# Two transformer layers on one core: written orders for the ends of the second layer, a memory product without its zeros, wide GpSimd operations in four pieces

## The chip, the cores and the metric

One core of one Trainium2 chip runs the whole program. The metric is the time of one execution on the device in microseconds (us). The engines are TensorE (PE in the profile; its weight loads are PEld), VectorE (DVE), ScalarE (ACT), GpSimd (POOL) and SyncE (SP), which here issues most transfers.

## What is computed

Eight batches of 512 tokens of width 256 go through two layers. Each layer normalises its input with a shift and a scale per batch, adds gated attention, normalises again and adds a gated mixture of experts. Layer 0 has causal attention and 64 experts, six for each token. Layer 1, which most of the change is about, is this:

```
q, k, v = x @ Wq.T, x @ Wk.T, x @ Wv.T               # q: 4 queries x 8 heads x 8; k, v: 8 heads x 8
probs   = softmax(scale * q . k)                     # no mask
a_dot   = probs @ v
s       = elu(q) seen as (tokens, 4, 64)
a_mem   = (s @ memory) / (s @ memory_norm)           # memory 64 x 64, memory_norm 64 x 1
out     = a_dot * (1 - w) + a_mem * w                # w = sigmoid(memory_weight)

scores  = sigmoid(x @ router_w.T); sc = scores + e_bias
3 of 8 groups by their two best, then 4 of 32 experts; weights sum to 2.5
each expert takes its first 160 tokens: silu(x Wg) * (x Wu) @ Wd
shared  = (silu(x @ sg.T) * (x @ su.T)) @ sd.T       # for every token
```

## The kernel before

The program is a row of blocks, each with one instruction list for every engine, and the engines wait for each other by semaphores: `setup`, `layer_zero` (attention and routing), `experts_any`, `layer_one` (attention and routing), `experts_capped`, `add_up`. A block begins when the one before has ended on all engines.

**`setup`** loads constants. ACT's queue loads the weight of the memory (`wmem`) and then `memr` in sixteen transfers (L169 to L172): `memory` and `memory_norm` four times along a diagonal in rows 128 x (4 x 65), twice for the two halves of q's 256 columns; the rest is zero. Behind them ACT does one exponential (L175), and VectorE begins its copies (L205) when that and TensorE's transposes (L236) are there.

**`layer_one`** works in units, a batch and a head: 64 units, each with four tiles of 128 queries. A unit's scores are made twice: TensorE multiplies q and k (L2143, into `side`), VectorE takes the maximum of every row (L1896), SP stores the maxima as extra rows of q, and the second product (L2155, into `st`) goes to ScalarE's exponential; then probabilities times v (L2163, into `pv`). q, k and v are split into bf16 parts and go through memory (`q_stack`, `k_stack`, `v_blocks`); `load_unit` on SP brings a unit back (L1545 to L1547).

Beside these units runs `side_work(p, t)`: 32 ticks for each batch, on every engine the same ticks in the same order. It prepares the next batch and ends the last one:
- GpSimd gathers six expert rows for each of four tiles of a batch (24 gathers, L1645) and VectorE sums them with weights (L1918, L1921). GpSimd gates them (L1679), adds the base (L1681), and takes the root (L1650) behind VectorE's statistics; ScalarE normalises (L1779), TensorE transposes (L2182) and projects to q, k and v (L2187); GpSimd and ScalarE make the bf16 parts, SP stores them (L1584 to L1588); the memory product follows elu (L2068).
- For a finished batch GpSimd adds both attentions (L1707, already four operations), gates (L1713), adds to the residual (L1717); after statistics and transposes TensorE makes router logits and the shared network; VectorE chooses experts (`choose`) and gives places (`place`, to L2041); GpSimd writes the expert rows (L1726, L1732), scatters them to the experts (16 scatters, L1671) and adds the shared rows (L1700).

All side products of TensorE go through one bank, `misc`; `take_bank` waits until the engine that reads it has finished the tile before. The first batch's preparation (p = -2, -1) has no units to run beside, nor has the last batch's end (p = 8, 9): there the ticks run alone, in the common order. GpSimd begins the block with memsets and index rows (L1616 to L1628). `prepare()` fills the experts' rows in memory.

**`layer_zero`** has the same form with its own lines; its wide GpSimd operations are L567, L594, L600, L607 and L610. VectorE's expert choice (L833 to L946) writes the indices (`gidx`) for its scatters (L560), and its scores wait for the maxima of L783. The memory product before:

```python
wide(misc[:, 0:260], lambda cc: elu[:, cc, i * P:(i + 1) * P],
     lambda cc: mem.memr[:, cc].rearrange("p j n -> p (j n)")).then_inc(a_mps, 1)
```

Of the kernel before, what the change touches and what calls it, by code (L numbers as in the profile page):

```python
# [6 lines left out]
F32 = mybir.dt.float32  # L7
# [6 lines left out]
P = 128  # L14
# [39 lines left out]
def setup(nc, mem, A):  # L54
# [18 lines left out]
    mem.memr = sb("memr", [P, CC, 4, 65], F32)  # L73
# [10 lines left out]
    with ExitStack() as c:  # L84
# [25 lines left out]
        def _(sp):  # L110
# [10 lines left out]
            sp.wait_ge(loaded, 16 * (10 + 16 + 16))  # L121
# [25 lines left out]
        def _(s):  # L147
# [117 lines left out]
def layer_zero(nc, mem):  # L265
# [20 lines left out]
    with ExitStack() as c:  # L286
# [243 lines left out]
        def _(pool):  # L530
# [34 lines left out]
            def add_shared(z):  # L565
                pool.wait_ge(g_gated, QB * z + QB)
                TT(xb[:, z % 2], xb[:, z % 2], gated[:, :, :], ALU.add).then_inc(base_ok, 1)  # L567

            def side_work(p, t):
# [19 lines left out]
                if live(b):  # L589
                    if t == 8:  # L590
                        pool.wait_ge(finished, G * (b + 1))
                        pool.wait_ge(gates_ld, 16 * (b + 1))
                        rows = att[:, :, :, :].rearrange("p g i n -> p i g n")
                        TT(rows, rows, gates[:, 0, :].rearrange("p (g n) -> p g n", g=G).unsqueeze(1).to_broadcast([P, QB, G, 4 * D]),  # L594
                           ALU.mult).then_inc(c_att, 1)
                    if t == 10:
                        pool.wait_ge(c_att, b + 1)
                        pool.wait_ge(xb_ld[b % 2], 16 * (b // 2 + 1))
                        rows = xb[:, b % 2].rearrange("p i (g n) -> p i g n", g=G)
                        TT(rows, rows, att[:, :, :, :].rearrange("p g i n -> p i g n"), ALU.add).then_inc(c_x1, 1)  # L600
                    if t == 15:
                        root(1, b, c_var, c_rstd)
                    if t == 20:
# [3 lines left out]
                        TT(hb[:, b % 2], xn_c[:, :, :], gates[:, 2, :].unsqueeze(1).to_broadcast([P, QB, C]), ALU.mult).then_inc(c_hrow, 1)  # L607
                    if t == 22:
                        pool.wait_ge(c_hrow, 2 * b + 1)
                        TT(hb[:, b % 2], hb[:, b % 2], gates[:, 1, :].unsqueeze(1).to_broadcast([P, QB, C]), ALU.add).then_inc(c_hrow, 1)  # L610
# [794 lines left out]
def layer_one(nc, mem):  # L1405
# [15 lines left out]
    q_units = q_stack.rearrange("r b (g d h t) s -> t r (b g) d h s", d=D, t=RT, h=HS)  # L1421
    k_units = k_stack.rearrange("r b (g d) s -> r (b g) d s", d=D)
    v_units = mem.v_blocks[1].rearrange("b g p i w -> (b g) p (i w)")
    with ExitStack() as c:
# [3 lines left out]
        def sem(n):  # L1428
# [14 lines left out]
        wq = sb("wq", [P, CC, C])  # L1443
# [61 lines left out]
        init, cleared, filled, wq_ok, vset, own, pown = (  # L1505
            sem(n) for n in ("init", "cleared", "filled", "wq", "vset", "own", "pown"))
# [1019 lines left out]
```

## Time and profile before

| | us |
|---|---|
| median of 3 runs (lowest, highest) | 2791.12 (2788.31, 2795.64) |
| profiled execution, its whole time | 2789.84 |
| its span, first to last instruction | 2788.0 |
| busy in the span: PE, PEld | 2005.4, 978.7 |
| busy in the span: DVE, ACT, POOL | 1846.9, 1293.1, 1170.4 |
| mean granted clock of TensorE | 0.863 |

The granted clock is a share of full speed: 1.0 is 2.4 GHz, 0.5 is 1.2 GHz, and a mean between them is a mixture. In the span the stages are: setup to 51.2; layer 0's loop to 847 and its end to 947; its experts to 1268; layer 1's first batch to 1361; the first units beside the fill to 1470; the loop to 2495; its end to 2598; its experts to 2730; the last addition to 2788. A busy share over the span mixes these, so the rows are read stage by stage. In the names, `_l` stands at tiles of the layers; times of rows are us from the first instruction.

### The profile page before, as it was taken

Reading aid. Unit: us, or ns where it says so; the run is one execution under the profiler, and the core shown is the slowest. Engines: PE = TensorE matmul, PEld = TensorE weight load, DVE = VectorE, ACT = ScalarE, POOL = GpSimd, SP = SyncE. Lnnn points to the kernel's source line nnn. Section 1 sums busy time; section 2 is a strip of 40 time slices with the busy share of each in tenths; the row PEclk is TensorE's granted clock in tenths of the full one; section 3 lists DMA queues with packets and bytes.
Section 4 is the critical chain, followed back from the end, with each engine's and each line's share of the span. In section 5 each row is a group of like instructions: output and inputs, shape, how many; then the busy total and the mean of one; then the engine's idle time right before and its main releaser. Section 6 shows DMA issues by size and latency. Waiting matters only on the chain. (4 is left out here: it accounts for less than half of the span.)

```text
span 2788.0 us, 41511 instructions
## 1 busy us (share of the span) xinstructions
PE 2005.4 (72%) x12156; PEld 978.7 (35%) x12157; DVE 1846.9 (66%) x4102; ACT 1293.1 (46%) x2828; POOL 1170.4 (42%) x1200
## 2 busy tenths in 40 slices
PE   4567777778775499991458788788888888873780
PEld 1233444444443388881112222222222222221450
DVE  3346778777768355552447888888888887853564
ACT  0244444435342266661136766566666666650230
POOL 1212446544455300004443546565565644435480
PEclk7688898899897799995569999999999899986795
DMA  3355554543227576772373223222222212100688
GB/s 104 105 154 175 170 178 156 172 153 99 83 80 228 154 217 217 217 218 88 98 264 85 71 73 94 83 79 76 72 81 70 82 40 60 46 17 9 165 173 261
DMA packets 352588, 346.42 MB, mean 124 GB/s; under 512 B 93356, under 2 KB 321827, under 8 KB 352410
## 3 DMA queue, kind: packets, MB, share of 16 engines
q1 hardware_dynamic: 296746, 231.97, 28.3%
q0 software_dynamic: 43264, 107.56, 12.8%
q10 hardware_dynamic: 12400, 4.74, 0.6%
q8 instruction: 84, 1.38, 0.2%
q14 instruction: 94, 0.77, 0.1%
HBM read 176.64 MB, written 182.50 MB: 129 GB/s over the span
## 5 line engine op out<-in xcount | busy, mean ns | idle before, releaser
L1896 DVE TENSOR_REDUCE negmax_l<-side_l 128x1 f32<-128x512 f32 x1024 | 673.5, 682 | 190.7 <-PE side_l L2143 187.7
L1854 ACT ACTIVATE pt_l<-st_l 128x512 f32<-128x512 f32 x1024 | 552.0, 595 | 315.9 <-PE st_l L2155 309.9
L2143 PE MATMUL side_l<-ks_l,qs_l 48*128 48x512 bf16 x1024 | 358.8, 416 | 89.7 <-DVE negmax_l L1896 71.8
L2155 PE MATMUL st_l<-qs_l,ks_l 51*128 51x512 bf16 x1024 | 342.0, 412 | 74.2 <-DMA qs_l<-mparts_l 65.5
L783 DVE TENSOR_REDUCE negmax_l<-side_l 128x1 f32<-128x384 f32 (+3 forms) x512 | 241.0, 483 | 184.1 <-PE side_l L1111 180.3
L742 ACT ACTIVATE wall<-st_l 128x256 f32<-128x256 f32 (+3 forms) x512 | 200.3, 435 | 260.6 <-PE st_l L1124 250.4
L2163 PE MATMUL pv_l<-pt_l,vb_l 128*32 128x512 f32 x2048 | 298.6, 657 | 12.2 <-ACT oT_l L1764 10.5
L560 POOL DMA_INDIRECT xs_d<-hb_l,gidx x192 | 196.5, 1023 | 96.8 <-issue 56.1
L1110 PE MATMUL side_l<-wall 96*128 96x384 bf16 (+3 forms) x512 | 167.0, 329 | 95.2 <-DVE negmax_l L783 72.7
L1645 POOL DMA_INDIRECT yk_l<-ys_d,gidx x192 | 190.7, 993 | 45.0 <-issue 41.1
L2143 PEld LDWEIGHTS side_l<-ks_l,qs_l 48*128 48x128 bf16 x1024 | 75.2, 96 | 380.0 <-DVE negmax_l L1896 251.0
L1123 PE MATMUL st_l<-wall 99*128 99x256 bf16 (+3 forms) x512 | 168.0, 331 | 49.3 <-DMA wall<-mparts_l 43.1
L1657 POOL TENSOR_TENSOR mrest_l<-mcopy_l,mparts_l 16x128 f32<-16x128 f32 x64 | 28.3, 442 | 400.4 <-ACT mcopy_l L1774 400.0
L1360 DVE COPY xT_e<-ps_x_e 128x512 f32<-128x512 f32 x128 | 82.6, 687 | 161.0 <-PE ps_x_e L1317 161.0
L1671 POOL DMA_INDIRECT xs_d<-hb_l,sidx_l x128 | 130.1, 1016 | 49.2 <-issue 37.1
L1336 PE MATMUL ps_h_e<-xT_e,wr_e 128*128 128x128 f32 x1024 | 130.4, 281 | 12.7 <-issue 11.2
L1617 POOL MEMSET ks_l<- 128x512 bf16 x4 | 1.9, 524 | 327.5 <-POOLq L2471 327.5
L1336 PEld LDWEIGHTS ps_h_e<-xT_e,wr_e 128*128 128x128 f32 x1024 | 120.2, 193 | 35.9 <-issue 35.5
L1157 PE MATMUL misc_l<-wall 128*128 128x256 f32 (+1 forms) x320 | 107.9, 482 | 28.7 <-DVE mrest_l L794 13.0
L1384 ACT ACTIVATE wr_e<-wall 128x256 f32 x256 | 85.5, 404 | 87.3 <-issue 44.5
L1349 PE MATMUL ps_y_e<-wall,aT_e 128*128 x512 | 121.3, 380 | 0.3 <-ACT aT_e L1399 0.3
L1111 PE MATMUL side_l<-mask_q,identb 128*128 128x128 bf16 x512 | 121.0, 237 | 0.0
(357 smaller groups left out, 4022.5 us busy)
## 6 DMA issues: line engine op xcount, KB each, us to landing
xs_d<-zrow_l POOLq DMA_DIRECT2D x32, 1024.0 KB, 6.0
xin_e<-xs_d SPq DMA_DIRECT2D x64, 512.0 KB, 4.4
ys_d<-y_e SPq DMA_DIRECT2D x64, 512.0 KB, 3.2
wall<-q_stack SPq DMA_DIRECT2D x32, 384.0 KB
qs_l<-q_stack SPq DMA_DIRECT2D x128, 96.0 KB
acc_d<-hb_l POOLq DMA_DIRECT2D x2, 4608.0 KB
wall<-in_L_ffn_w_experts SPq DMA_DIRECT2D x8, 1024.0 KB, 9.6
base_d<-xb_l SPq DMA_DIRECT2D x16, 512.0 KB, 3.3
```

Source lines behind the costliest of these rows:

```text
L560: g.indirect_dma_start(out=mem.xs_d[0:SLOTS[0] + 1, :], out_offset=bass.IndirectOffsetOnAxis(ap=mem.gidx[:, z * QB + n // K, n % K:n % K + ...
L742: act(pt[:, s % 2, j, lo_:hi_], st[:, (g * 4 + j) % 3, lo_:hi_], ACT.Exp, scale=scale).then_inc(exp_done, 1)
L783: V.tensor_reduce(negmax[:, u % 2, j, s:s + 1], side[:, n % 3, 0:(s + 1) * P], axis=AX.X, op=ALU.max, negate=True).then_inc(items, 1)
L1110: mm(side[:, n % 3, 0:w_], qs[k][0:RD, j, s * P:(s + 1) * P], ks[k][0:RD, 0:w_], start=True, stop=False)
L1123: mm(st[:, n % 3, lo_:hi_], ks[k][0:KR, s * P:(s + 1) * P], qs[k][0:KR, j, lo_:hi_], start=True, stop=False)
L1336: op = mm(ps_h[:, h, q, :], wr[:, k, 2 * h + q, cc * P:(cc + 1) * P], xT[:, 2 * h + q, cc * P:(cc + 1) * P], start=(cc == 0), stop=(cc == ...
L1645: g.indirect_dma_start(out=yk[:, r, :], out_offset=None, in_=mem.ys_d[0:SLOTS[0] + 1, :], in_offset=bass.IndirectOffsetOnAxis(ap=mem.gidx[ ...
L1854: act(pt[:, s % 2, ORDER[o], :], st[:, (g * 4 + o) % 3, :], ACT.Exp, scale=scale).then_inc(exp_done, 1)
L1896: V.tensor_reduce(negmax[:, u % 2, max_col(j), s:s + 1], side[:, n % 3, :], axis=AX.X, op=ALU.max, negate=True).then_inc(items, 1)
L2143: mm(side[:, n % 3, :], qs[k][r:r + RD, h, s * P:(s + 1) * P], ks[k][r:r + RD, :], start=True, stop=True).then_inc(mx_done, 1)
L2155: mm(st[:, n % 3, :], ks[k][r:r + KR, s * P:(s + 1) * P], qs[k][r:r + KR, h, :], start=True, stop=True).then_inc(st_done, 1)
L2163: last = mm(pv[32 * j:32 * j + VW, :], vb[k][:, s, :], pt[:, s % 2, j, :], start=(s == 0), stop=(s == QB - 1))
```

## The change

- `memr` is 128 x (2 x 65): two copies on a diagonal, four transfers. The memory product is two matmuls of 130 columns, one for each half of q, instead of two of 260 that add up; this holds for all eight batches.
- q's weight is used in its own column order, so its permuted copy `wq` (two VectorE copies) goes. `q_stack` is laid out the other way: a store writes to every second row, a load reads 48 runs of 2 KB instead of 96 of 1 KB.
- First batch: GpSimd begins with one small memset and the 24 gathers; the other memsets (`clear`) stand behind the root. VectorE gates, adds the base and takes statistics tile by tile, normalises itself and makes the bf16 remainders, the minimum and elu. TensorE's transposes, projections, V and memory products go to banks of their own (`st`, `side`, `misc`, `pv`). SP stores each part when it is there (`store_first`). TensorE waits for the copies, V and the memory products before its first scores.
- Last batch: VectorE and GpSimd share the four tiles of the residual sum; one power is the root, VectorE normalises; TensorE makes logits and all shared projections into separate banks; VectorE does `choose` and `place` without a break and then the shared network's steps; GpSimd's order is shared rows of batch 6, sums, two scatters of batch 6, root, two scatters, expert rows, twelve scatters, sixteen scatters of batch 7, shared rows of batch 7.
- The GpSimd operations on [128, 1024] (five lines in layer 0, eight in layer 1) are four operations on 256 columns each; one is shown.

```diff
-        for cc in range(CC):
-            for j in range(4):
-                q(mem.memr[j:j + 125:4, cc, j, 0:64], A["L1_attn_memory"][32 * cc:32 * cc + 32, :]).then_inc(loaded, 16)
-                q(mem.memr[j:j + 125:4, cc, j, 64:65], A["L1_attn_memory_norm"][32 * cc:32 * cc + 32, :]).then_inc(loaded, 16)
+        for j in range(2):
+            q(mem.memr[64 * j:64 * j + 64, j, 0:64], A["L1_attn_memory"]).then_inc(loaded, 16)
+            q(mem.memr[64 * j:64 * j + 64, j, 64:65], A["L1_attn_memory_norm"]).then_inc(loaded, 16)
...
-            TT(xb[:, z % 2], xb[:, z % 2], gated[:, :, :], ALU.add).then_inc(base_ok, 1)
+            for i in range(QB):
+                last = TT(xb[:, z % 2, i], xb[:, z % 2, i], gated[:, i], ALU.add)
+            last.then_inc(base_ok, 1)
...
-q_units = q_stack.rearrange("r b (g d h t) s -> t r (b g) d h s", d=D, t=RT, h=HS)
+q_units = q_stack.rearrange("r b (t g d h) s -> t r b g d h s", d=D, t=RT, h=HS)
+q_rows = q_stack.rearrange("r b (q h) s -> h r b q s", h=HS)
...
     @block.sync
+        def store_first():
+            for q, done in enumerate((a_p0, a_p1, a_p2)):
+                for m in range(CC):
+                    sp.wait_ge(done, m + 1)
+                    for _, r0, step, n in [run for run in a1["q_runs"] if run[0] == q]:
+                        dst = q_rows[m][r0:r0 + step * (n - 1) + 1:step, 0].rearrange("r q s -> q r s")
+                        sp.dma_start(dst, parts[:, m, q, :].unsqueeze(1).to_broadcast([P, n, S])).then_inc(stored, 16)
+                sp.wait_ge(done, 3)
+                for _, r0, step, n in [run for run in a1["k_runs"] if run[0] == q]:
+                    dst = k_stack[r0:r0 + step * (n - 1) + 1:step, 0].rearrange("r q s -> q r s")
+                    sp.dma_start(dst, parts[0:GD, 2, q, :].unsqueeze(1).to_broadcast([GD, n, S])).then_inc(stored, 16)
+                if q == 1:
+                    sp.wait_ge(a_v, 1)
+                    sp.dma_start(mem.v_blocks[1][0].rearrange("g p i w -> p i g w"), vs[:, :, :, :]).then_inc(stored, 16)
         load_base(0)
-        for p in (-2, -1):
-            for t in range(TICKS):
-                side_work(p, t)
+        load_base(1)
+        store_first()
...
     @block.gpsimd
+        def sum_rows(b, i):
+            return TT(t4[:, i, :].rearrange("p (j g d) -> p j g d", j=4, g=G),
+                      att[:, b % 2, :, i, :].rearrange("p g (j d) -> p j g d", j=4),
+                      amem[:, b % 2, i, :].rearrange("p (j g d) -> p j g d", j=4, g=G), ALU.add)
+        def last_rows(b):
+            pool.wait_ge(finished, G * (b + 1))
+            pool.wait_ge(a_mem, QB * (b + 1))
+            pool.wait_ge(c_ld, 16 * (b + 1))
+            pool.wait_ge(base_st[b % 2], 16 * (b // 2))
+            for i in range(QB // 2, QB):
+                do(sum_rows(b, i))
+                do(TT(t4[:, i], t4[:, i], gates[:, 0, :], ALU.mult))
+                TT(xb[:, b % 2, i], x[:, b % 3, i], t4[:, i], ALU.add).then_inc(tail_x1, 1)
...
+        g.memset(half[:, :], -0.5).then_inc(cleared, 1)
+        for i in range(QB * K0):
+            gather(i)
+        pool.wait_ge(a_var, 1)
+        pool.wait_ge(cleared, 1)
+        TT(rstd[:, 0], mv[:, 0, :, 1], half[:, :], ALU.pow).then_inc(a_rstd, 1)
+        clear()
...
+        b, z = B - 1, B - 2
+        add_shared(z)
+        last_rows(b)
+        scatter(z, 0, 2)
+        pool.wait_ge(c_var, b + 1)
+        TT(rstd[:, 1], mv[:, 1, :, 1], half[:, :], ALU.pow).then_inc(c_rstd, 1)
+        scatter(z, 2, 2)
+        expert_rows(b)
+        shift_rows(b)
+        scatter(z, 4, QB * K - 4)
+        scatter(b, 0, QB * K)
+        add_shared(b)
...
     @block.scalar
+        def first_batch():
+            projected(0)
+            projected(1)
+            second_part(0)
+            projected(2)
+            second_part(1)
+            second_part(2)
+            wait(a_vps, 1)
+            wait(vset, 1 + G)
+            act(vs[:, :, :, 0:D], st[:, 2, 0:QB * GD].rearrange("p (i g d) -> p i g d", g=G, d=D), ACT.Identity,
...
     @block.vector
+        def first_batch():
+            wait(base_ld, 32)
+            for i in range(QB):
+                for k in range(K0):
+                    add(i * K0 + k)
+                wait(added, (i + 1) * K0)
+                mark(TT(acc[:, 0, i], acc[:, 0, i], gate0[:, :], ALU.mult))
+                settled()
+                op = TT(x[:, 0, i], acc[:, 0, i], base_in[:, i], ALU.add)
+                if i < QB - 1:
+                    mark(op)
+                    settled()
+                else:
...
+            TS(mv[:, 0, :, 1], mv[:, 0, :, 1], EPS, None, ALU.add).then_inc(a_var, 1)
+            wait(a_rstd, 1)
+            for i in range(QB):
+                op = TS(xn[:, 0, i], x[:, 0, i], mv[:, 0, i, 0:1], rstd[:, 0, i:i + 1], ALU.subtract, ALU.mult)
+            op.then_inc(a_xn, 1)
...
+            for i in range(QB // 2):
+                mark(TT(t4[:, i, :].rearrange("p (j g d) -> p j g d", j=4, g=G),
+                        att[:, b % 2, :, i, :].rearrange("p g (j d) -> p j g d", j=4),
+                        amem[:, b % 2, i, :].rearrange("p (j g d) -> p j g d", j=4, g=G), ALU.add))
+                settled()
+                mark(TT(t4[:, i], t4[:, i], gates[:, 0, :], ALU.mult))
+                settled()
+                mark(TT(xb[:, b % 2, i], x[:, b % 3, i], t4[:, i], ALU.add))
+                settled()
+            for _ in placing:
...
+            for _ in choose(b):
+                settled()
+            for _ in place(b):
+                settled()
+            for h in range(2):
+                wait(g_th, 2 * b + h + 1)
+                STT(out=th[:, h, :], in0=th[:, h, :], scalar=1.0, in1=side[:, h, :], op0=ALU.add, op1=ALU.mult).then_inc(g_t, 1)
+                wait(g_ups, 2 * b + h + 1)
+                wait(g_t, 2 * b + h + 1)
+                STT(out=hid[:, h, :], in0=(side[:, 2], st[:, 0])[h], scalar=0.5, in1=th[:, h, :], op0=ALU.mult, op1=ALU.mult).then_inc(g_hid, 1)
...
     @block.tensor
+        def memory_rows(bank, i):
+            for h in range(HS):
+                last = mm(bank[:, h * 130:(h + 1) * 130], elu[:, h, i * P:(i + 1) * P], mem.memr[:, :, :].rearrange("p j n -> p (j n)"), start=True, stop=True)
+            return last
...
+        def first_batch():
+            wait(a_xn, 1)
+            for cc in range(CC):
+                turn_to(st[:, cc], 0, cc, a_turn)
+            wait(a_h, 2)
+            for m in range(CC):
+                wide(side[:, m, :], lambda cc: mem.named["wqT"][:, cc, m * P:(m + 1) * P], lambda cc: hT[:, 0, cc, :]).then_inc(a_proj, 1)
+            wide(side[0:GD, 2, :], lambda cc: mem.named["wkT"][:, cc, :], lambda cc: hT[:, 0, cc, :]).then_inc(a_proj, 1)
+            for i in range(QB):
+                last = wide(st[:, 2, i * GD:(i + 1) * GD], lambda cc: hT[:, 0, cc, i * P:(i + 1) * P], lambda cc: mem.named["wvT"][:, cc, :])
+            last.then_inc(a_vps, 1)
+            wait(a_elu, 1)
+            for i in range(QB):
+                memory_rows((misc, pv, st[:, 0], st[:, 1])[i], i).then_inc(a_mps, 1)
+            bank_free[0] = (a_mem, QB)
+            wait(a_full, 3)
+            wait(a_v, 1)
+            wait(a_mem, QB)
...
+            last.then_inc(c_lps, 1)
+            for h in range(2):
+                wide(side[:, h, :], lambda cc: mem.named["sgT"][:, cc, h * P:(h + 1) * P], lambda cc: hT[:, 1, cc, :]).then_inc(g_gps, 1)
+            for h in range(2):
+                wide((side[:, 2], st[:, 0])[h], lambda cc: mem.named["suT"][:, cc, h * P:(h + 1) * P], lambda cc: hT[:, 1, cc, :]).then_inc(g_ups, 1)
+            take_bank(d_slot, b + 1)
+            wait(d_picked, b + 1)
+            for i in range(QB):
+                mm(misc[:, i * E:(i + 1) * E], mem.before[:, :], selb[:, i, :], start=True, stop=False)
+                last = mm(misc[:, i * E:(i + 1) * E], mem.onesb[:, :], cs[:, b % 2, i, :], start=False, stop=True)
+            last.then_inc(d_cnt, 1)
+            wait(g_hid, 2 * b + 2)
+            wait(evac, U)
```

## Rows read from the trace of the kernel before

**Rows 1.** windows by stage: busy us (and instructions) of PE, PEld, DVE, ACT, POOL; clock, DMA

```profile
51.20:847.00 795.80, 579.71 (x4036) 312.55 (x4036) 532.06 (x1433) 340.22 (x767) 338.33 (x326) 0.86 0.44 139
...
1268.00:1361.00 93.00, 19.94 (x52) 10.31 (x52) 20.50 (x53) 10.38 (x17) 54.59 (x59) 0.56 0.33 93
...
1470.00:2495.00 1025.00, 849.61 (x4990) 263.83 (x4990) 847.04 (x1790) 665.30 (x1334) 521.60 (x576) 0.94 0.24 69
...
2495.00:2598.00 103.00, 21.66 (x64) 11.76 (x64) 26.03 (x82) 5.10 (x9) 47.67 (x45) 0.62 0.05 12
```

**Rows 2.** waits of the whole span: us in total, times, longest us

```profile
PE side_l L1110 <- DVE negmax_l L783: 72.7, 46, 3.3
...
PE side_l L2143 <- DVE negmax_l L1896: 71.8, 148, 4.3
```

**Rows 3.** timeline of setup: start, length, engine, line, operation, [idle before <- releaser]

```profile
35.50 2.73 PE L236 MATMUL pst_s<-ident,mod 8*128 8x8 f32 x24 [8.15 <-DVE tmp_s L202]
...
42.25 0.62 ACTq L172 DMA_DIRECT2D memr<-in_L_attn_memory_norm  x1
...
43.22 0.15 DVE L205 TENSOR_SCALAR wmem<-wmem 128x1 f32<-128x1 f32 x1 [7.78 <-ACT wmem L175]
```

**Rows 4.** timeline of layer 1's start, all engines

```profile
1274.03 1.04 POOL L1645 DMA_INDIRECT yk_l<-ys_d,gidx  x1 [0.27 <-POOL hb_l L1628]
...
1305.64 0.49 DVE L1921 SCALAR_TENSOR_TENSOR acc_l<-yk_l,wk,acc_l 128x256 f32<-128x256 f32 x1 [0.68 <-DMA yk_l<-ys_d,gidx]
...
1313.96 1.04 POOL L1650 TENSOR_TENSOR rstd_l<-mv_l,half_l 128x4 f32<-128x4 f32 x1 [3.00 <-DVE mv_l L1931]
...
1321.83 3.42 PE L2187 MATMUL misc_l<-hT_l,wq_l 128*128 128x512 f32 x4 [0.96 <-ACT hT_l L1784]
...
1331.23 2.00 PE L2187 MATMUL misc_l<-wvT,hT_l 128*128 128x64 f32 x16 [0.68 <-ACT full_l L1805]
...
1340.21 4.60 SPq L1584 DMA_DIRECT2D q_stack<-parts_l  x6
...
1347.51 0.61 SPq L1588 DMA_DIRECT2D v_blocks<-vs_l  x1
...
1355.06 0.86 SPq L1545 DMA_DIRECT2D qs_l<-q_stack  x1
...
1361.02 1.03 PE L2143 MATMUL side_l<-ks_l,qs_l 48*128 48x512 bf16 x3 [10.71 <-DMA vb_l<-v_blocks]
```

**Rows 5.** timeline inside the second layer's loop

```profile
2114.95 2.37 POOL L1681 TENSOR_TENSOR x_l<-acc_l,base_in_l 128x1024 f32<-128x1024 f32 x1
...
2115.44 2.03 DVE L2018 TENSOR_TENSOR fits_l<-fits_l,selb_l 128x128 f32<-128x128 f32 x1
...
2118.14 0.39 PE L2143 MATMUL side_l<-ks_l,qs_l 48*128 48x512 bf16 x1 [1.42 <-DVE negmax_l L1896]
```

**Rows 6.** groups by line: count, busy us, mean ns, idle before and releaser

```profile
L1921 DVE SCALAR_TENSOR_TENSOR acc_l<-yk_l,wk,acc_l 128x256 f32<-128x256 f32 x160 | 102.9, 643 | 21.7 <-DMA yk_l<-ys_d,gidx 21.4
...
L1707 POOL TENSOR_TENSOR t_l<-att_l,amem_l 128x256 f32<-128x256 f32 x32 | 22.6, 745 | 0.1
```

**Rows 7.** one line's instructions: ns least/median/most, first and last start us

```profile
L925 DVE TENSOR_TENSOR shift_l<-ranks_l,limit_l x8: 425/2547/2549, 302.1 to 899.2; 128x256 f32<-128x256 f32 x8
```

**Rows 8.** timeline of GpSimd behind layer 0's loop

```profile
905.99 0.99 POOL L560 DMA_INDIRECT xs_d<-hb_l,gidx  x1 [3.74 <-DVE gidx L938]
```

**Rows 9.** timeline of TensorE in layer 1's loop

```profile
1777.15 1.14 PE L2187 MATMUL misc_l<-memr,elu_l 128*128 128x260 f32 x4
```

**Rows 10.** timeline of layer 1's end

```profile
2539.55 3.78 PE L2187 MATMUL misc_l<-hT_l,sgT 128*128 128x512 f32 x4 [6.80 <-DVE th_l L2077]
...
2562.92 0.99 POOL L1671 DMA_INDIRECT xs_d<-hb_l,sidx_l  x1 [4.21 <-DVE hb_l L2041]
...
2582.18 0.98 POOL L1671 DMA_INDIRECT xs_d<-hb_l,sidx_l  x1 [0.30 <-issue]
...
2593.48 0.38 SPq L2326 DMA_DIRECT2D wgu_e<-in_L_ffn_W_gate  x1
```

More of the change, by code:

```diff
@@ L1659, in split, with scatter @@
                 TT(mparts[:, u % 2, 2, :], mrest[:, :], mparts[:, u % 2, 1, :], ALU.subtract).then_inc(m_split, 1)
+            def scatter(z, first, count):
+                if first == 0:
+                    pool.wait_ge(d_w, z + 1)
+                    pool.wait_ge(d_listed, z + 1)
+                    pool.wait_ge(c_hrow, 2 * z + 2)
+                for n in range(first, first + count):
+                    tile, k = n // K, n % K
+                    g.indirect_dma_start(out=mem.xs1_d[0:SLOT1 + 1, :],
+                                         out_offset=bass.IndirectOffsetOnAxis(ap=sidx[:, z % 2, tile, k:k + 1], axis=0),
+                                         in_=hb[:, z % 2, tile, :], in_offset=None,
+                                         bounds_check=SLOT1, oob_is_err=False).then_inc(sent[z % 2], 16)
@@ new lines, in add_shared, with expert_rows @@
+            def add_shared(z):
+                pool.wait_ge(g_gated, 2 * z + 2)
+                for i in range(QB):
+                    last = TT(xb[:, z % 2, i], xb[:, z % 2, i], gated[:, i], ALU.add)
+                last.then_inc(base_ok, 1)
+            def expert_rows(b):
+                pool.wait_ge(c_xn, b + 1)
+                if b == 0:
+                    pool.wait_ge(filled, 16 * (SLOT1 // (4 * P) + NSUM))
+                if b >= 2:
+                    pool.wait_ge(sent[b % 2], 16 * QB * K * (b // 2))
+                for i in range(QB):
+                    last = TT(hb[:, b % 2, i, 0:C], xn[:, 1, i], gates[:, 2, :], ALU.mult)
+                last.then_inc(c_hrow, 1)
+                g.iota(hb[:, b % 2, :, ID_COL].bitcast(I32), pattern=[[P, QB]], base=b * S, channel_multiplier=1).then_inc(pown, 1)
+                do.n += 1
@@ L1712, in side_work @@
                         pool.wait_ge(c_sum, b + 1)
-                        do(TT(t4[:, :, :], t4[:, :, :], gates[:, 0, :].unsqueeze(1).to_broadcast([P, QB, C]), ALU.mult))
+                        for i in range(QB):
+                            last = TT(t4[:, i], t4[:, i], gates[:, 0, :], ALU.mult)
+                        do(last)
                     if t == 10:
@@ L1860, in _ @@
             evacuate(U - 1)
-            for p in (B, B + 1):
-                for t in range(TICKS):
-                    side_work(p, t)
+            last_batch(B - 1)
         @block.vector
@@ L2101, in _ @@
+            first_batch()
+            wait(cleared, 9)
             for n in range(32):
@@ L2114, in _ @@
                         next(work)
-            work = side_work(B)
-            for j in range(4):
-                next(work)
-            finish(U - 1)
-            for _ in work:
-                pass
-            for _ in side_work(B + 1):
-                pass
+            last_batch(B - 1)
         @block.tensor
```

267 lines of the change are left out of this document (175 added, 92 removed).

## Prediction

> **What bounds the kernel now.** I read the windows by stage first. The kernel is a row of stages, and a saving is worth what its own stage makes of it. What stands out is that the two attention loops are full: in the second layer's loop TensorE is busy 849.6 of 1025 us, VectorE 847.0, GpSimd 521.6, the clock granted at 0.94; in the first layer's loop the same engines have 579.7, 532.1 and 338.3 of 796 us [rows 1]. The 93 us ahead of the second loop and the 103 us behind it are the opposite: TensorE works 19.9 and 21.7 us, nobody is busy for more than 55, the clock is 0.56 and 0.62 [rows 1]. Those two stretches are one chain of single steps, so there a removed step returns its whole time. In the loops the waits decide: TensorE stood 72.7 us for VectorE's maxima in layer 0 and 71.8 us in layer 1 [rows 2]. GpSimd has room in both loops. Then I read the timelines of setup, of the two ends of layer 1, and of a few wide GpSimd operations.
>
> **Setup (four loads of `memr` for sixteen): -4.9 us.** The sixteen loads stand in ACT's queue and the last one, issued at 42.25 for 0.62, is what VectorE waits 7.78 us for (through ACT's exponential, which is queued behind them) until 43.22 [rows 3]. Twelve fewer at some 0.65 are 7.8 us. But VectorE's next work needs TensorE's transposes too, which end at 35.50 + 2.73 = 38.23 [rows 3]. So the start goes from 43.22 to about 38.35: -4.9. Bounds 4 to 5.5.
>
> **First batch of layer 1: -26 us.** Before, the order is: memsets, the first gather at 1274.03, the last weighted sum at 1305.64, gate, base, statistics, root, normalisation, the first projection at 1321.83, then projections, their bf16 parts and V in turns through one bank (V at 1331.23), the stores from 1340.21, V's store issued last at 1347.51, the first load at 1355.06 when V's store had landed, the first score matmul at 1361.02 [rows 4]. After:
> - The memsets go behind the gathers, which start at about 1268.6 instead of 1274.03 and keep their pitch (24 of them, the same sums behind): last sum 1300.2, -5.4.
> - From the last sum to the first projection it was 16.2 us. Now VectorE gates and adds each tile while later gathers run, so what is left is one tile of two operations of about 0.45 each, one tile of statistics 0.45, four aggregations 0.83, one addition 0.17, with hops some 3.2; one GpSimd power of 1.04 (at 1313.96 [rows 4]); four normalising operations, 1.5; eight transposes back to back with the two modulations, 3.1. Sum 9.3: projection at about 1309.6.
> - The first projection keeps its 3.42 at the lower clock, the next two 1.98 and 1.93, V 2.00 [rows 4]; into four banks they follow each other, so V is done 9.4 us after the projection's start (it was 11.4). The last third part is there at about +10.5: ACT does three copies of 0.60, three of 0.63 and three of 0.55, VectorE the subtractions between them.
> - SP issues eleven stores as their parts come, 0.6 to 0.77 each (six in 4.60 [rows 4]). The order puts V's before the last part's three; V's is issued at about +12.2 and the last at +15. V's took 7.0 us from ending its issue to the load behind it [rows 4]; so loads start at +19.3, scores 6.0 us behind (1355.06 to 1361.02): 1309.6 + 25.3 = 1334.9 instead of 1361.0, **-26**. The memory product and its reads (in the gap while stores land) lie beside this: after elu they need about 8 us, to about +20; without that cover they would cost those 8. Now the waits: TensorE waits for the memory products before its first scores, and behind that stand only scores that have no data yet.
> - Bounds: 20, if VectorE's normalisation is held by GpSimd's memsets and V lands late; 30, if the last store lands in 4 us. The loads now read 2 KB runs instead of 1 KB and the store rows are written at stride 2; no row shows that difference, I take it as nothing, and 1 us either way is in the bounds. The weight copy that is dropped lay in idle time of VectorE.
>
> **Wide GpSimd operations as four pieces.** A two-input VectorE operation whose inputs lie in SBUF stands until the GpSimd operation beside it has ended: at 2114.95 a GpSimd addition runs for 2.37, and a comparison on VectorE that starts in its middle takes 2.03 and ends with it, after which TensorE's scores come with 1.42 us of idle time [rows 5]. The group rows show how often: L1921 runs 160 times at a mean of 643 ns, where 0.49 is its time beside nothing [rows 4, 6]; L925 runs 8 times, 425 ns at the least and 2547 in the median [rows 7]. Summed over ten such groups VectorE loses about 67 us in layer 0 (26 of them after 700 us) and 36 us in the second loop. What a piece costs is in the trace, since L1707 is already four operations of 256 columns: mean 745 ns [rows 6], so four take 2.8 to 3.0 instead of 2.37. Beside these four VectorE's L1921 took 0.51 to 0.96. So the change shortens a stall of up to 2.4 us to one of at most about 0.7, at +0.5 on GpSimd, which has room.
> [...] The Trainium skill (SBUF — State Buffer, "Who interferes with whom") has the shared port locked for a whole instruction; it doesn't say who gets it between two pieces that stand back to back, so rival A is open by it.
> How much reaches the end? Only stalls that TensorE stands behind, and part of these is taken up by other waits. In the second loop both engines are at 83%, so I take a third of the 36 and a little: **-13** (4 to 20). In layer 0's loop TensorE's share is 73%, so I take a good third of the 41 before 700 us, -14.5. In its tail one chain leads: a scatter waits 3.74 us for the list of indices [rows 8], which VectorE had late because single steps there stood for 2.4 to 2.9 us behind wide operations: -5.5 (3 to 6.2). Layer 0 together **-20** (8 to 30).
>
> **Memory product: -9 us.** Four matmul records of 260 columns take 1.14 us at the upper clock [rows 9]. V's projection gives the price of narrow ones: sixteen records of 64 columns in 2.00, 0.125 each [rows 4]. Four of 130 columns would be 0.65: 0.45 to 0.5 saved on each of 28 tiles in the loop (seven batches of four), 12.7 us of TensorE's time. In a loop where TensorE is the busiest by little I let 70% through: -9 (3 to 13).
>
> **Last batch: -29.5 us.** Before, the shared network's gate projection waits 6.80 us for VectorE, which is choosing experts, and the choice in turn waits for the network's elementwise steps in the common order; the first scatter of the last batch runs at 2562.92, the last of sixteen at 2582.18 (pitch 1.285, 0.98 long), the next block's first load at 2593.48 [rows 10]. After, from the start at 2495.5:
> - Rows of four tiles in two engines: GpSimd two tiles of three pieces, 6 x 0.745 = 4.5 [rows 6], VectorE two in about 3.2 and then the old list of 2.7; statistics behind it: variance at about 2505 (two scatters stand in front of GpSimd's power, which ends at 2506); x normalised 2508, hT 2511.
> - Logits 3.6 at the lower clock and the exponential: 2515. The choice without interruption is VectorE's own work, about 10.5 to the counts and 4.3 for the places: weights at about 2530, instead of 2562.
> - GpSimd meanwhile: sixteen scatters of batch 6 (20.6), the power, eight pieces of expert rows (6): from 2501.8 to 2530. So both arrive together, scatter 7 runs from about 2531 to 2551.5, and the shared rows (2.9, which were done beside the choice before) come behind: 2554.5. The 10.3 us between the last GpSimd work and the next block's load I leave: 2564 instead of 2593.5, **-29.5**. The shared network is done on TensorE and VectorE by about 2540 beside the scatters; without that cover it would be 10 to 12 us on the path.
> - Bounds: 33, if the addition's end doesn't count; 23, if VectorE's choice is held by GpSimd pieces as it was by wide operations.
>
> **Sum.** -4.9 - 20 - 26 - 13 - 9 - 29.5 = -102.4. The profiled execution took 2789.84 (span 2788.0): 2687.4. The median of the runs is 1.3 above it: **2689**. Low ends sum to -62 (2729), high ends to -132 (2659).
>
> **The rivals.**
> - A: VectorE gets no turn between pieces that stand back to back, so the loops give nothing and pay +0.5 on the few pieces that lie on a chain, some 6 us. For it: pieces follow each other at once. Against it: the 0.51 beside L1707. Only setup, the two ends and the memory product count: 2789.84 - 69.4 + 6 = 2726, median **2728**. Chance 0.17.
> - B: the stalls return fuller: the part of VectorE's loss that TensorE stood directly behind is about 31 us in layer 0 and 22 in layer 1, which with the tail is 58 where I took 33: **2664**. Against it: waits tend to move to another engine. Chance 0.15.
> - C, the slower side: TensorE's clock. In the second loop 0.94 means about 12% of the time at the lower of its two levels (1.2 of 2.4 GHz) [rows 1]; in the emptier stretches, where the engine idled before, the grant was 0.56 and 0.62 [rows 1]. Shorter products leave TensorE with more gaps. Every percent of the loop moved to the lower level costs 10.25 x 0.83 = 8.5 us, since its work there doubles in time, so it decides from 12% more on: the cold share would have to double; at 14% more the time is **2808**. Against it: the loop shrinks by 2.2% and TensorE's work by 1.5%, so its share stays at 83%. Chance 0.04. The Trainium skill (TensorE: Matmul & The Clock Gate, "HAM oscillation") names waits between groups of matmuls as what lets the clock fall; no row here shows the loop doing so more than now.
> - D: the written orders don't do what they say, since a wait of another queue (V's store, scatter of batch 6) holds the ends as before; the ends' 55.5 us and half of the 42 from the loops stay where they are: **2765**, up to no change. Chance 0.04.
>
> **How the numbers follow.** The forecast of 2689 has 0.60. A measurement of this kernel can tell about 0.3%, 8.4 us. Faster: 0.60 + 0.17 + 0.15 + half of D = 0.94; within: 0.02; slower: 0.04. The range takes in A, B and the sums of the bounds: 2650 to 2735; C, D and the far ends are left out.
>
> **What would show it.** Right: VectorE's first copy in setup near 38.4; the first score matmul of layer 1 some 26 us earlier, counted from its block's first memset or gather; L1921's mean near 500 ns, L925's below 1 us; memory blocks of 0.65; layer 1's last stretch near 73 us, with scatter 7 directly behind scatter 6. Wrong: L1921's and L925's means as before (A), a granted clock in the loop clearly below 0.94 (C), a first load still waiting long after the last store (D).

## The result and the profile after

The changed kernel takes 2707.03 us in the median of four runs (2700.30 to 2716.82), the kernel before 2790.20 beside it: a ratio of 0.9702, with a 95% interval of 0.9668 to 0.9735. That is 83 us less, where 102 were forecast; 2707 lies inside the range. The profiled execution has a span of 2707.4, so 80.6 us less than before.

These are the windows by stage of the changed kernel, cut at the same instructions as those of before (columns as in [rows 1]):

```profile
45.56:928.37 882.81, 626.02 (x4177) 339.69 (x4177) 562.16 (x1589) 355.64 (x796) 436.82 (x503) 0.85 0.48 149
...
1245.37:1315.89 70.52, 16.24 (x52) 9.98 (x53) 31.53 (x70) 8.31 (x13) 38.67 (x47) 0.55 0.45 123
...
1425.89:2444.48 1018.59, 841.14 (x4986) 261.47 (x4978) 823.16 (x1791) 662.81 (x1333) 548.05 (x738) 0.93 0.25 70
...
2444.48:2518.17 73.69, 21.19 (x65) 13.58 (x65) 27.16 (x91) 3.02 (x5) 46.20 (x52) 0.60 0.07 19
```

Cut in the same way, before had 51.45 us of setup, 900.62 in layer 0, 92.54 in layer 1's first batch, 1024.45 in its loop and 103.04 at its end. So the 80.6 us came like this:

| stage | forecast | this execution |
|---|---|---|
| setup | -4.9 | -5.9 |
| layer 0 | -20 | -17.8 |
| first batch of layer 1 | -26 | -22.0 |
| loop of layer 1 (pieces -13, product -9) | -22 | **-5.9** |
| last batch of layer 1 | -29.5 | -29.3 |

Everything else together moved by 0.3. The third row of the windows stands against this one of before:

```profile
1471.02:2495.47 1024.45, 848.59 (x4986) 263.63 (x4978) 846.88 (x1792) 664.40 (x1333) 521.60 (x576) 0.94 0.24 69
```

VectorE works 24 us less in the loop, TensorE 7 us less, GpSimd 26 us more, and the loop is 6 us shorter. The waits inside the loop say where that went (us, times, longest), first before, then after:

```profile
PE side_l L2143 <- DVE negmax_l L1896: 56.2, 124, 2.8
...
PE st_l L2155 <- DMA qs_l<-mparts_l: 34.9, 25, 5.0
...
DVE stats_l L1926 <- POOL xb_l L1717: 11.4, 4, 2.9
```

```profile
PE side_l L2359 <- DVE negmax_l L2014: 49.4, 119, 2.1
...
PE st_l L2371 <- DMA qs_l<-mparts_l: 47.7, 31, 3.7
...
DVE stats_l L2044 <- POOL xb_l L1799: 20.4, 4, 5.1
```

TensorE waits 6.8 us less for VectorE's maxima, and 12.8 us more for the rows that these maxima become. Such a row is split into parts by GpSimd (L1682 to L1684) and sent by SP.

**Setup.** VectorE starts its copies 0.04 after TensorE's transposes end (34.56 + 2.72) and no longer behind ACT:

```profile
37.32 0.15 DVE L204 TENSOR_SCALAR wmem<-wmem 128x1 f32<-128x1 f32 x1 [2.82 <-PE pst_s L235]
```

**First batch.** In this timeline the four normalising operations take 5.54 us, because GpSimd's memsets start just ahead of them:

```profile
1277.49 0.49 DVE L2039 SCALAR_TENSOR_TENSOR acc_l<-yk_l,wk,acc_l 128x256 f32<-128x256 f32 x1 [0.87 <-DMA yk_l<-ys_d,gidx]
...
1281.07 1.91 POOL L1643 MEMSET ks_l<- 128x512 bf16 x4
...
1281.14 5.54 DVE L2240 TENSOR_SCALAR xn_l<-x_l,mv_l,rstd_l 128x256 f32<-128x256 f32 x4 [1.17 <-POOL rstd_l L1813]
...
1289.57 6.65 PE L2403 MATMUL side_l<-hT_l,wqT 128*128 128x512 f32 x8 [0.87 <-ACT hT_l L1871]
...
1309.97 0.82 SPq L1553 DMA_DIRECT2D qs_l<-q_stack  x1
...
1315.89 1.01 PE L2359 MATMUL side_l<-ks_l,qs_l 48*128 48x512 bf16 x3 [7.60 <-DMA vb_l<-v_blocks]
```

**Last batch.** GpSimd's queue is now full from the first scatter to the last addition; the experts' first product follows at 2518.17:

```profile
2452.99 1.03 POOL L1694 DMA_INDIRECT xs_d<-hb_l,sidx_l  x1 [3.15 <-DVE hb_l L2159]
...
2499.83 0.97 POOL L1694 DMA_INDIRECT xs_d<-hb_l,sidx_l  x1 [0.30 <-issue]
...
2500.82 2.76 POOL L1703 TENSOR_TENSOR xb_l<-xb_l,gated_l 128x256 f32<-128x256 f32 x4
```

### The profile page after: what moved, and what is told of

Same layout as the page of the kernel before. It is cut to its first block and busy times, and to the rows that moved or that the text cites. A ratio compares the mean times of both kernels' runs of the same rounds, so it can differ in the third digit from the quotient of the medians.

```text
span 2707.4 us, 41648 instructions
## 1 busy us (share of the span) xinstructions
PE 1992.9 (74%) x12156; PEld 980.8 (36%) x12157; DVE 1803.5 (67%) x4129; ACT 1286.1 (48%) x2820; POOL 1212.2 (45%) x1484
## 3 DMA queue, kind: packets, MB, share of 16 engines
q8 instruction: 84, 1.38, 0.2%
## 5 line engine op out<-in xcount | busy, mean ns | idle before, releaser
L1670 POOL DMA_INDIRECT yk_l<-ys_d,gidx x192 | 189.5, 987 | 45.8 <-issue 41.1
L1682 POOL TENSOR_TENSOR mrest_l<-mcopy_l,mparts_l 16x128 f32<-16x128 f32 x64 | 28.3, 443 | 379.8 <-ACT mcopy_l L1861 379.4
```

Of the source, the lines that this page charges most:

```text
L1670: g.indirect_dma_start(out=yk[:, r, :], out_offset=None, in_=mem.ys_d[0:SLOTS[0] + 1, :], in_offset=bass.IndirectOffsetOnAxis(ap=mem.gidx[ ...
```

## The experiments

All times are medians; each ratio is to the kernel before, run beside it on the same chip, with its 95% interval. Medians of different chips differ by 1 to 3 us, so kernels are compared by ratio.

**The changed kernel again.**

> The changed kernel once more, beside the others on one chip. Both theories: about 0.970 of the kernel before (2707 of 2790), with the single runs spread over some 16 us as in its first four runs (2700.3 to 2716.8), the fastest at the highest granted clock. If the clock sets the spread, time against mean clock falls on one line of about 2 us for each 0.001; if it doesn't, they scatter.

Measured 2706.67, 0.9696 (0.9673 to 0.9719). Its loop took 1023.1 in the profile, where the first execution had 1018.6, so the loop gives 1.4 to 5.9 us; VectorE's 24 us less are there again (823.3), TensorE's 7 are not (848.6). Nine runs of this kernel lie between 2696 and 2717. The slower ones mostly have the lower mean clock (2716.8 at 0.862, 2700.3 at 0.870), but at 0.862 there are also 2706.7 and 2709.4: the trend is there, a line it is not.

**Layer 1's loop with whole operations** (eight lines, one shown):

```diff
-                        for i in range(QB):
-                            last = TT(x[:, a % 3, i], acc[:, a % 2, i], base_in[:, i], ALU.add)
-                        last.then_inc(x_ok, 1)
+                        TT(x[:, a % 3], acc[:, a % 2], base_in[:, :, :], ALU.add).then_inc(x_ok, 1)
```

> The eight wide GpSimd lines of layer 1's loop are whole again; the first and the last batch, layer 0 and all else stay as changed. Forecast theory (pieces are worth 13 us in this loop, and another cause lost them): 2707 + 13 = 2720, with TensorE's wait for VectorE's maxima back up from 49 to about 56 us and its wait for the rows of maxima unchanged at about 48. Rival (freed time comes back as a wait for the rows of maxima, which GpSimd's split sends later): 2707 within 4 us, the first wait up to 56 and the second down to about 35.

Measured 2705.22, 0.9695 (0.9673 to 0.9717): no difference. Both waits moved as the rival said:

```profile
PE side_l L2357 <- DVE negmax_l L2012: 58.4, 129, 2.8
...
PE st_l L2369 <- DMA qs_l<-mparts_l: 36.4, 26, 4.6
```

**The old memory product** (with eight loads of `memr` in setup in place of four):

```diff
-                    last = mm(bank[:, h * 130:(h + 1) * 130], elu[:, h, ...], mem.memr[:, :, :]..., start=True, stop=True)
+                    last = mm(bank[:, 0:260], elu[:, h, ...], mem.memr[:, h]..., start=(h == 0), stop=(h == HS - 1))
```

> Only the memory product is as before: two matmuls of 260 columns with a zero half that add up, for all eight batches (eight loads of memr, not four). Forecast theory: 9 us slower than the changed kernel (2716), 12.7 us more TensorE time in the loop. Rival (TensorE isn't what ends the loop; its share of time at the lower clock rises when it has less to do): within 4 us of 2707, granted clock of the loop higher by 0.005 or more.

Measured 2704.27, 0.9689 (0.9670 to 0.9708): no difference either. A higher clock in the loop isn't shown (0.93, against 0.93 and 0.92), so the rival's reason isn't the one. The products lie in the sixth unit of a batch. Here is the sixth stretch (defined below) of the fourth batch, first with 260 columns, then with 130 in the second execution of the changed kernel:

```profile
1878.07:1896.02 17.95, 15.39 (x85) 4.83 (x85) 16.86 (x47) 10.51 (x21) 1.46 (x3) 1.00 0.07 22
```

```profile
1878.30:1895.87 17.57, 14.63 (x85) 4.52 (x85) 16.72 (x47) 10.40 (x21) 1.46 (x3) 1.00 0.07 23
```

VectorE is busy 16.86 of 17.95 us there. The shorter products save TensorE 0.76 us and the stretch 0.38. That holds at a clock of 1.00. In other batches the sixth stretch takes 21 to 23 us at a lower clock with VectorE no busier, so VectorE alone doesn't end it there; what the products are worth in those batches isn't shown apart.

From here on the loop is read in stretches: from the end of one unit's division on VectorE (L2024 in the changed kernel, one for each of the 64 units) to the next. Means over the third to sixth batch, in us:

| kernel | 1st | 2nd | 3rd | 4th | 5th | 6th | 7th | 8th | sum |
|---|---|---|---|---|---|---|---|---|---|
| before | 14.8 | 14.2 | 20.1 | 17.1 | 24.1 | 17.9 | 18.6 | 14.9 | 141.8 |
| changed | 13.8 | 13.5 | **24.1** | 16.7 | 21.5 | 19.6 | 18.6 | 13.5 | 141.3 |
| changed, again | 14.0 | 13.8 | 23.3 | 16.7 | 21.9 | 20.3 | 18.6 | 13.6 | 142.3 |
| layer 1 whole | 13.7 | 14.7 | 20.1 | 16.8 | 24.3 | 17.6 | 18.6 | 14.4 | 140.2 |
| maxima split earlier | 15.3 | 13.3 | 24.9 | 16.0 | 23.4 | 21.8 | 18.6 | 13.7 | 147.0 |
| two lines whole | 13.5 | 14.8 | 20.1 | 17.2 | 23.7 | 18.5 | 18.6 | 13.5 | 140.0 |
| scatters leave a gap | 14.3 | 13.4 | 19.2 | 15.7 | 24.4 | 19.2 | 18.6 | 13.5 | 138.3 |
| scatters late | 13.5 | 13.5 | **19.2** | 15.6 | **18.5** | 20.5 | 18.6 | 13.5 | 132.9 |
| late, layer 1 whole | 13.7 | 13.4 | 18.8 | 15.9 | 22.2 | 18.9 | 18.6 | 14.5 | 136.1 |

The change shortens the first, second and eighth by about 1 us each, as hoped, and lengthens the third by 4. (With layer 1 whole the first is as short, 13.7, so that one is not the pieces' doing.)

The fifth and the sixth have to be read together. These are the two in the third batch of the changed kernel's first execution, then in the fourth:

```profile
1713.91:1737.90 23.99, 19.57 (x97) 7.82 (x97) 17.40 (x37) 10.87 (x21) 16.50 (x21) 0.72 0.59 160
1737.90:1755.47 17.57, 14.63 (x85) 4.52 (x85) 16.72 (x47) 10.40 (x21) 1.46 (x3) 1.00 0.08 23
...
1855.54:1873.82 18.28, 15.29 (x97) 6.00 (x97) 16.73 (x36) 10.71 (x21) 14.85 (x20) 0.91 0.71 185
1873.82:1895.88 22.06, 16.86 (x85) 4.90 (x85) 16.89 (x47) 10.50 (x21) 1.46 (x3) 0.85 0.09 26
```

In the third batch the fifth is slow, at a clock of 0.72, and the sixth short at 1.00; in the fourth the fifth is quick, at 0.91, and the sixth slow at 0.85. The second execution alternates as well. So these means are mixtures of two forms, and the sum of the two says more: 42.0 before, 41.1 and 42.2 changed, 39.0 with late scatters. What decides between the forms isn't shown.

The timeline of the third stretch in the third batch, first before, then after, shows how:

```profile
1723.60 2.38 POOL L1713 TENSOR_TENSOR t_l<-t_l,gates_l 128x1024 f32<-128x1024 f32 x1
...
1726.97 0.42 POOL L1659 TENSOR_TENSOR mparts_l<-mrest_l,mparts_l 16x128 bf16<-16x128 f32 x1
...
1732.60 0.39 PE L2155 MATMUL st_l<-qs_l,ks_l 51*128 51x512 bf16 x2 [1.10 <-DMA qs_l<-mparts_l]
```

```profile
1669.56 3.02 POOL L1793 TENSOR_TENSOR t_l<-t_l,gates_l 128x256 f32<-128x256 f32 x4
...
1673.51 0.41 POOL L1684 TENSOR_TENSOR mparts_l<-mrest_l,mparts_l 16x128 bf16<-16x128 f32 x1
...
1679.88 0.39 PE L2371 MATMUL st_l<-qs_l,ks_l 51*128 51x512 bf16 x2 [3.63 <-DMA qs_l<-mparts_l]
```

GpSimd has a gather and a scatter in every tick here, sums, gates, splits the maxima and adds the residual one after the other. The gate takes 3.02 instead of 2.38 and the split behind it comes later; TensorE, which got to this point sooner, stands 3.63 us instead of 1.10. Then its clock falls. These windows of the changed kernel start at 1673.89, 4 us each, and the two below them stand at about the same place in the kernel before:

```profile
1673.89:1677.89 4.00, 2.30 (x5) 0.77 (x5) 0.40 (x2) 1.23 (x2) 3.52 (x6) 1.00 0.22 72
1677.89:1681.89 4.00, 2.01 (x13) 0.40 (x15) 2.51 (x6) 1.09 (x2) 3.37 (x5) 0.92 0.13 36
1681.89:1685.89 4.00, 4.00 (x12) 1.29 (x8) 2.43 (x8) 1.90 (x4) 3.09 (x3) 0.65 0.46 140
```

```profile
1731.15:1735.15 4.00, 2.90 (x18) 0.81 (x18) 2.77 (x6) 2.87 (x6) 3.23 (x4) 1.00 0.12 34
1735.15:1739.15 4.00, 3.81 (x21) 0.94 (x19) 3.86 (x12) 3.35 (x9) 3.09 (x4) 1.00 0.56 184
```

In the third window TensorE is busy for all of the 4 us, at 0.65 of its clock, with 12 instructions; the kernel before did 21 in 3.81 us at 1.00.

**The split one tick earlier:**

```diff
-                    if s == 2 and u + 1 < U:
+                    if s == 1 and u + 1 < U:
                         split(u + 1)
```

> Changed kernel with one step moved: GpSimd splits the next unit's maxima one tick earlier (ahead of the side work of the unit's second tick, not its third). In the changed kernel this step starts up to 5.9 us after its data are there, in some 26 of 58 units, since GpSimd is still at gathers, scatters and pieces, and TensorE waits 47.7 us in the loop for the rows of maxima. If that wait is what took the freed time: it falls below 30 us and the time by 8 to 15 us, to about 2695. If another wait stands right behind it: within 4 us of 2707. If GpSimd, waiting earlier for ScalarE's copy, delays its other work: slower by 3 to 10.

Measured 2727.11, 0.9779 (0.9757 to 0.9802): 20 us slower, twice the size of the third case.

```profile
PE side_l L2359 <- DVE negmax_l L2014: 81.9, 165, 4.2
...
DVE stats_l L2044 <- POOL xb_l L1799: 29.9, 7, 6.1
...
PE st_l L2371 <- DMA qs_l<-mparts_l: 18.0, 20, 2.5
```

The wait for the maxima's rows fell from 47.9 (the changed kernel's second execution) to 18.0, and the next one stood behind it. GpSimd's residual sum comes later, VectorE's statistics wait for it, in front of the maxima in VectorE's order, and TensorE waits for those. So it is not the split alone that is late, it is the whole queue of GpSimd.

**Two lines whole, the gate and the residual:**

> Changed kernel with two of layer 1's eight lines whole again, the gating and the residual sum of a finished batch (ticks 9 and 10); the other six stay in pieces. Theory: in the third unit of each batch GpSimd's chain (sum, gate, split of the maxima, residual, with a gather and a scatter in every tick) ends last; in pieces it is 1.2 us longer, TensorE stands longer for the maxima's rows, its clock falls, and the unit takes 24 us instead of 20, which eats what the pieces give in the units beside it. So: third unit back to 20 to 21 us in batches 2 to 5, first, second and last unit stay at 13.4 to 14; loop 10 to 18 us shorter, time 2690 to 2697. Rival (the loop's pace is set elsewhere, as with the products): 2706 within 4, the third unit's gain given back in the fifth and sixth.

Measured 2706.50, 0.9695 (0.9671 to 0.9719). The third stretch came back to 20.1 as expected; the gain didn't, since the second and the fifth grew. The rival's figure holds.

**Scatters with a gap, then late:**

```diff
-                if live(z) and 6 <= t < 6 + QB * K:
-                    scatter(z, t - 6, 1)
+                if live(z) and (6 <= t < 8 or 11 <= t < 9 + QB * K):
+                    scatter(z, t - 6 if t < 8 else t - 9, 1)
```

> Changed kernel, all lines in pieces, but GpSimd's scatters leave out the three ticks of that chain (8, 9, 10) and come three ticks later from tick 11 on. Same theory: 3 x 1.3 us leave the chain, so the third unit falls from 24 to 20 or below, the loop by 10 to 20 us: 2687 to 2697. Rival: the scatters only move into units four to six, whose GpSimd work is as late, and these grow by as much: 2706 within 4.

Measured 2693.13, 0.9643 (0.9618 to 0.9668): 14 us faster than the changed kernel, by the third stretch (19.2). The second kernel goes further, with `18 <= t < 16 + QB * K` and `t - 16`:

> Changed kernel, all lines in pieces; after its first two, a batch's scatters wait until tick 18, so that GpSimd has none in ticks 8 to 17 and works them off in units six to eight, where it is nearly idle (1.5 us busy of 17.6 in the sixth). Theory (GpSimd's lateness for the maxima's split makes TensorE wait, and a wait lowers its clock for the rest of the unit): beyond leaving out three ticks (2693), units four and five shrink too, by 2 to 4 us a batch: 2675 to 2688. Rival (behind the third unit another chain ends last): 2693 within 4.

Measured **2671.38**, 0.9584 (0.9554 to 0.9613): 31 us faster by the ratio (against 0.9696), more than expected. The third stretch is 4.9 us shorter than in the changed kernel, the fifth and sixth together 2.1 (the fifth fell to 18.5, the sixth took back a part). The waits of the loop:

```profile
PE side_l L2359 <- DVE negmax_l L2014: 46.4, 127, 1.3
...
PE st_l L2371 <- DMA qs_l<-mparts_l: 30.9, 32, 4.2
...
DVE stats_l L2044 <- POOL xb_l L1799: 2.7, 4, 0.7
```

No instruction was removed, and GpSimd's busy time in the loop is the same (546.2 against 548.0). The loop went from 1018.6 to 985.2.

**Late scatters with layer 1 whole, and with the old product:**

> The kernel with late scatters (2671), with layer 1's eight loop lines whole again. Theory (the pieces are worth something in this loop, but only where GpSimd's chain doesn't end last): 5 to 13 us slower, 2676 to 2684. Rival (pieces give nothing in this loop under any order): 2671 within 4.

Measured 2684.86, 0.9613 (0.9587 to 0.9638). By the ratio that is 8 us slower than in pieces, by the medians 13; the intervals overlap. The fifth and sixth stretch together take 41.1 us, in pieces 39.0. Against the same layer 1 with the scatters where they were (0.9695), late scatters still give 20 to 23 us: most of their worth doesn't need the pieces.

> The kernel with late scatters, with the old memory product of two matmuls of 260 columns. The products lie in the sixth unit of a batch, where VectorE is busy 16.9 of 17.6 to 18 us in the kernels so far. If VectorE ends that unit in any case: within 4 us of 2671. If the 12.7 us of TensorE's time counted once GpSimd no longer holds it up: 2678 to 2684.

Measured 2675.42, 0.9582 (0.9555 to 0.9609): the same as with the new product. The reason that was expected, VectorE ending the sixth unit in any case, isn't shown: with late scatters the sixth stretch takes 18.9 to 21.9 us with VectorE busy 17.0 to 17.3 of them, with the old product 18.0 to 21.3. These five runs (2666.5 to 2680.2) stand on one chip beside those with layer 1 whole (2680.7 to 2688.6): in pieces each of them is faster, by 9 us in the median.

**Layer 0 with whole operations** (five lines back):

> Changed kernel with layer 0's five wide lines whole again; layer 1 stays. Forecast theory: layer 0 (setup's end to the experts' first product) goes back from about 880 to about 900 us: 2727. Rival (as in layer 1 the pieces give nothing in the loop, and only the chain behind it counts): 2712, with the loop's part unchanged.

Measured 2731.20, 0.9790 (0.9764 to 0.9816): 25 us slower, the forecast theory. Its layer 0 took 899.5 us in the profile, 17 and 19 more than in the two profiles of the changed kernel; the rest of the 25 lies in the spread of the runs. Of the 17.8 us that the changed kernel saves in its profile, 16.1 lie in the loop (796.65 to 780.50) and 1.7 behind it.

**The memsets of the first batch later:**

```diff
-            clear()
             for i in range(10):
                 gather(QB * K0 + i)
+            clear()
```

> Changed kernel with GpSimd's memsets of the first batch moved once more, from behind the root to behind the next ten gathers. In the changed kernel VectorE's four normalising operations take 5.54 us beside these memsets, and 1.61 in the last batch where no memset runs. Theory: they fall to about 1.6, the first projection and the first scores come 3.9 us earlier, time 2703. Rival (the stores and their transfers end at the same time, whatever comes before): first scores at the same distance from the first gather (70 us), 2707 within 2.

Measured 2702.66, 0.9682 (0.9656 to 0.9708). The time alone can't tell 4 us, the profile can: 65.0 us from the block's first VectorE instruction to the first scores, and 69.5 to 70.5 in ten profiles that keep the changed order here, 68.9 in an eleventh.

```profile
1284.13 1.38 DVE L2240 TENSOR_SCALAR xn_l<-x_l,mv_l,rstd_l 128x256 f32<-128x256 f32 x4 [1.17 <-POOL rstd_l L1813]
...
1298.70 4.00 DVE L2258 TENSOR_SCALAR low_l<-full_l 128x1024 f32<-128x1024 f32 x1
```

The second line is a one-input operation that had 0.68 in the changed kernel and stands beside the moved memsets now. ScalarE and the memory product wait for it, but the first scores don't: they are released later, by the load of V.

**Three together:**

> The same, and the memsets behind the ten gathers, and in the last batch the shared rows of batch 7 added by VectorE in place of GpSimd behind its last scatter. If the parts add up: 5 us less in the first batch and 2.5 less at the end than the kernel with late scatters alone. Rival: the last block waits for the scatters' transfers anyway, so only the 5 us come.

Measured **2664.37**, 0.9552 (0.9525 to 0.9579), the fastest here: 40 us below the changed kernel by the ratios (against 0.9696), 127 below the one before. Against late scatters alone the profile shows 3.8 us less in the first batch (66.1), where 5 were expected, and 1.5 at the end (71.8), where 2.5 were.

## Why the prediction was right or wrong

- **Setup, right.** The sixteen loads were the wait and the transposes the floor: 4.95 us of the start's 5.9 are the step [rows 3]; TensorE was 0.95 ahead in this execution anyway. In the eleven profiles with this setup layer 0 begins at 45.6 to 47.1, so the saving lies between 4.4 and 5.9.
- **Layer 0, right in sum.** A two-input operation of VectorE that stood for a whole GpSimd operation now stands for a piece: L925's median of 2547 ns [rows 7] is 922 as L932. The loop gave 16.1 (14.5 forecast); the tail gave 1.7 and, in the second execution, 3.4, where 5.5 were counted: the wait of 3.74 for the list of indices [rows 8] is gone, but the scatters ahead of it begin 1.2 later behind the loop's end than before, and each addition in pieces takes 0.4 more. Rival A is out in this layer.

```profile
L932 DVE TENSOR_TENSOR shift_l<-ranks_l,limit_l x8: 426/922/927, 296.8 to 876.2; 128x256 f32<-128x256 f32 x8
...
882.24 0.99 POOL L559 DMA_INDIRECT xs_d<-hb_l,gidx  x1 [0.16 <-issue]
```

- **First batch, one term mis-sized.** The gathers and sums came within 0.4 us of the working. From the last sum to the first projection it took 12.1 us instead of 9.3 (the terms listed for this add up to 8.8), from there to the first scores 26.3 instead of 25.3. The "four normalising operations, 1.5" measured 5.54; these 4.0 more are the shortfall in the main, and without memsets beside them the whole stretch takes 65.0 us, not 70.5. It was in the bounds ("if VectorE's normalisation is held by GpSimd's memsets"). The Trainium skill (SBUF — State Buffer, "Who interferes with whom") has `tensor_scalar` among the operations that may take the port shared with GpSimd; the trace agrees, with 5.54 beside memsets and 1.38 without. I had looked for this only at two-input operations.
- **Loop of layer 1, wrong.** The failed step is "a third of the 36 and a little: -13" together with "I let 70% through: -9". Both asked how much TensorE waits for VectorE [rows 2] and treated GpSimd as idle at half its time. Undone one by one, neither is worth anything. The pieces make the second and eighth stretch shorter and the third longer, where GpSimd's queue ends last. "+0.5 on GpSimd, which has room" was the wrong sentence: over the loop it has room, in ticks 8 to 17 it has too little. VectorE did get 21 of its 36 us back (844.0 busy in the loop with layer 1 whole, 823.2 in pieces), but TensorE's wait for the maxima fell by 7 to 13 only, and its wait for the rows of maxima rose by 13. The product's term was too large from its start: a block takes 0.71 us at the upper clock, not 0.65, and a batch of them saved TensorE 0.76 us where 12.7 over seven batches were counted; where the clock is 1.00, VectorE ends that stretch, and in the other batches the reason stays open.

```profile
1878.36 0.71 PE L2408 MATMUL misc_l<-memr,elu_l 128*128 128x130 f32 x4 [1.05 <-DVE att_l L2024]
```

- **One sign that failed.** L1921's mean, forecast near 500 ns, is 574 as L2039 (643 before). Operations of 512 columns on GpSimd were left whole, and VectorE still stands for them, here for 2.38 us with such a one beside it:

```profile
2121.27 2.38 DVE L2039 SCALAR_TENSOR_TENSOR acc_l<-yk_l,wk,acc_l 128x256 f32<-128x256 f32 x1
2121.74 1.20 POOL L1767 TENSOR_TENSOR rest_l<-full_l,parts_l 64x512 f32<-64x512 f32 x1
```

- **The clock, rival C, in small.** The loop's mean fell only from 0.94 to 0.93, and the kernel wasn't slower. But a lengthened wait inside a stretch did cost its own length and then some at the lower clock. The memory product's lighter load on TensorE had no part in it.
- **Last batch, right.** -29.3 against -29.5, and by the order forecast: weights at 2479.8 as the scatters of batch 6 end, those of batch 7 directly behind them, the shared rows last.
- The range held because setup, layer 0 and the two ends carried 75 us of the saving alone; the loop's two terms could both come to nothing inside it.

## What to carry to other kernels

A queue's busy share over a loop says nothing about the ticks in which everything falls due; look at how late the engine comes to the one step that others wait for. Before cutting an operation into dearer pieces on such an engine, move work out of its crowded ticks: here that was worth 31 us, and only then were the pieces worth something in this loop, about 8 by ratios whose intervals overlap, 9 in runs on one chip. And a wait of TensorE can cost more than its length: in the third stretch it grew by 2.5 us, the clock fell behind it, and the stretch grew by 4.

## What the runs showed of the hardware that was not expected

- VectorE gets its turn between GpSimd's pieces that stand back to back: 922 ns in place of 2547.
- A GpSimd memset, which reads nothing, can hold a one-input operation of VectorE (`TENSOR_SCALAR` on f32 here): 5.54 us for four that take 1.38, and 4.00 for one that takes 0.68.
- One wait of 3.63 us ended in a window of 4 us at 0.92 of the full clock, and the next 4 us, with TensorE busy throughout, had 0.65; with a wait of 1.10 us at about the same place both windows had 1.00.
